# Two attentions and two expert stages on one core: the order of the projections' products, and the place where the experts' rows are cleared

### What is the reference?

```python
# 1: attention A, 2: experts, 3: attention B, 4: experts; B, T, D = 8, 1024, 256, all f32
def attention_a(x, Wq, Wk, Wv, Wo, E):       # 16 heads of 16; keys and values in 4 groups
    q = (x @ Wq.T) ; k = (x @ Wk.T) ; v = (x @ Wv.T)          # split into heads, k and v repeated
    scores = einsum('bhqd,bhkd->bhqk', q * 0.25, k)
    bias = einsum('bhqd,kqd->bhqk', q * 0.25, E[clip(k - q, -127, 127) + 127])
    return softmax(scores + bias) @ v @ Wo.T                  # heads joined before Wo

def attention_b(x, ...):                     # 16 heads of 16, biases, no relative term
    return softmax((x @ wq.T + bq) . (x @ wk.T + bk) * 0.25) @ (x @ wv.T + bv) @ wo.T + bo

def ffn(x, w_router, w_gate, w_up, w_down):  # 32 experts, top 1, 320 rows each
    probs = softmax(x @ w_router) ; top1 = argmax(probs)
    pos = rank of the token in its expert ; accepted = pos < 320
    buf = zeros(32 * 320 + 1, 256).at[slot].set(x)            # rows that no token takes stay zero
    y = (silu(buf @ w_gate) * (buf @ w_up)) @ w_down          # by expert
    return x + where(accepted, y[slot] * gate, 0)

x = x + attention_a(layernorm(x)) ; x = x + ffn(layernorm(x))
x = x + attention_b(layernorm(x)) ; x = x + ffn(layernorm(x))
```

### Which lines change?

In `project`, TensorE's `multiply` keeps the values' products and the queries' and keys' products become steps of their own, with the turning of the next chunk between the queries' and the keys'. ScalarE's `first_parts` is split in the same way, with the copy of the next chunk between. Both projections use this. The zeros for `expert_in` are no longer stored in project A but in attention A, 640 KB every 32 windows, from a smaller tile of zeros that is read five times over; the 129 KB for `relative_rows` stay in project A.

```diff
--- before.py
+++ after.py
@@ -297,15 +297,13 @@
 
                 def clear_rows(c, half, b):
 
-                    zeros, zeroed, buf, rel_rows = clear
-                    rows = buf.rearrange("(b h p r) d -> b h p (r d)", b=B, h=2, p=P)
-                    sp.dma_start(rows[b, half], zeros[:, 0:rows.shape[3]]).then_inc(zeroed, 16)
+                    zeros, zeroed, rel_rows = clear
                     left = rel_rows.rearrange("a (b s) p c -> a b p s c", b=B)[half, b, :, :, 0:P + 1]
                     sp.dma_start(left, zeros[:, 0:2 * (P + 1)].rearrange("p (s c) -> p s c", s=2)).then_inc(zeroed, 16)
 
                 chunks(sp, ([(2, load)] if A else []) + [(0, store)] + ([(0, clear_rows)] if clear else []))
                 if clear:
-                    sp.wait_ge(clear[1], 2 * 16 * 2 * B)
+                    sp.wait_ge(clear[1], 16 * 2 * B)
                 for m in range(M):
                     sp.wait_ge(s["parts_out"][m], 16 * 2 * B * (2 if A and m > 1 else 1))
                 for half in range(2):
@@ -365,13 +363,16 @@
                     wait(act, s["v_mm"], c - 1)
                     nc.scalar.copy(xT[:, half, :, :], pT[:, :, :]).then_inc(s["xt_ready"], 1)
 
-                def first_parts(c, half, b):
-                    for m, (prod, rows, scale, col) in enumerate(tensors):
-                        act.wait_ge(s["qf"], M * c + (m + 1))
-                        wait(act, s["parts_out"][m], (2 * b + half) * (32 if A and m > 1 else 16))
-                        nc.scalar.copy(parts[0:rows, m, 0, :], full[0:rows, m, :]).then_inc(s["q1"], 1)
-
-                chunks(act, [(1, root), (0, first_parts), (1, copy)])
+                def first_parts(first, past):
+                    def step(c, half, b):
+                        for m in range(first, past):
+                            rows = tensors[m][1]
+                            act.wait_ge(s["qf"], M * c + (m + 1))
+                            wait(act, s["parts_out"][m], (2 * b + half) * (32 if A and m > 1 else 16))
+                            nc.scalar.copy(parts[0:rows, m, 0, :], full[0:rows, m, :]).then_inc(s["q1"], 1)
+                    return step
+
+                chunks(act, [(1, root), (0, first_parts(0, 2)), (1, copy), (0, first_parts(2, M))])
 
             @block.gpsimd
             def _(pool):
@@ -415,14 +416,20 @@
                             last = nc.tensor.matmul(pV[:, t, :], xT[:, half, d, t * P:(t + 1) * P],
                                                     wvT[:, d, :], start=(d == 0), stop=(d == 1))
                     last.then_inc(s["v_mm"], 1)
-                    wait(pe, s["qf"], M * c)
-                    for k, (wT, at, rows) in enumerate(products):
-                        for d in range(2):
-                            last = nc.tensor.matmul(pR[k][0:rows, :], wT[:, d, at:at + rows],
-                                                    xT[:, half, d, :], start=(d == 0), stop=(d == 1))
-                        last.then_inc(s["mm"], 1)
-
-                chunks(pe, [(0, multiply), (1, turn)])
+
+                def products_of(first, past):
+
+                    def step(c, half, b):
+                        wait(pe, s["qf"], M * c)
+                        for k in range(first, past):
+                            wT, at, rows = products[k]
+                            for d in range(2):
+                                last = nc.tensor.matmul(pR[k][0:rows, :], wT[:, d, at:at + rows],
+                                                        xT[:, half, d, :], start=(d == 0), stop=(d == 1))
+                            last.then_inc(s["mm"], 1)
+                    return step
+
+                chunks(pe, [(0, multiply), (0, products_of(0, 2)), (1, turn), (0, products_of(2, len(products)))])
     give_back()
 
 
@@ -507,7 +514,7 @@
     give_back()
 
 
-def attend(nc, kind, Q, K, V, OV, RD, emb, RR, MD, identF, residual=None):
+def attend(nc, kind, Q, K, V, OV, RD, emb, RR, MD, identF, residual=None, clear=None):
 
 
 
@@ -664,13 +671,23 @@
                     sp.dma_start(RD[body].rearrange("q h (a t) -> (q h a) t", t=SUMS),
                                  inv[:, body % 2, :]).then_inc(s["rd_out"], 16)
 
+                def clear_rows(g):
+
+                    zeros, zeroed, buf = clear
+                    part = g // (UNITS * WIN // (2 * B))
+                    sp.dma_start(buf.rearrange("(b p r) d -> b p r d", b=2 * B, p=P)[part],
+                                 zeros[:, 0:D].unsqueeze(1).broadcast_to([P, E * CAP // (2 * B * P), D])).then_inc(zeroed, 16)
+
                 if residual:
                     sp.dma_start(bo[:, :], residual[1].rearrange("(a n) -> a n", a=1)
                                  .broadcast_to([P, D])).then_inc(s["bias_row"], 16)
                 windows([(24, WIN, load_queries), (20, 2 * WIN, load_keys), (14, 2 * WIN, load_values)]
                         + ([(LEAD_REL - 1, 1, store_relative), (LEAD_REL - 3, 1, load_relative)] if A else [])
                         + [(LEAD_TURN - 1, WIN, store_max), (LEAD_TURN - 2, WIN, load_max), (-WIN - 2, WIN, store_out),
-                           (-BODY * WIN - 5, BODY * WIN, load_sums), (-BODY * WIN - 11, BODY * WIN, store_inverse)])
+                           (-BODY * WIN - 5, BODY * WIN, load_sums), (-BODY * WIN - 11, BODY * WIN, store_inverse)]
+                        + ([(0, UNITS * WIN // (2 * B), clear_rows)] if clear else []))
+                if clear:
+                    sp.wait_ge(clear[1], 2 * 16 * 2 * B)
                 for k in range(2):
                     sp.wait_ge(s["od_out"][k], 16 * UNITS // 2)
                 sp.wait_ge(s["rd_out"], 16 * UNITS // BODY)
@@ -1397,7 +1414,7 @@
         gate, gidx = sb("gate", [P, NT]), sb("gidx", [P, NT], U32)
         s, give_back = semaphores(nc, "id_zero id_one")
         once = ExitStack()
-        zeros = once.enter_context(nc.sbuf_tensor("zeros", [P, CAP * E * D // P // (2 * B)], F32))
+        zeros = once.enter_context(nc.sbuf_tensor("zeros", [P, 2 * (P + 1)], F32))
         clearing, clearing_done = semaphores(nc, "zeroed")
         with nc.Block() as block:
             @block.gpsimd
@@ -1418,10 +1435,11 @@
               "r": w_router}
         we = {"gate": w_gate, "up": w_up, "down": w_down}
 
-        project(nc, "A", x, None, wa, Q, KA, VA, identF, clear=(zeros, clearing["zeroed"], BUF, RR))
+        project(nc, "A", x, None, wa, Q, KA, VA, identF, clear=(zeros, clearing["zeroed"], RR))
+        attend(nc, "A", Q, KA, VA, OV, RD, emb, RR, MD, identF,
+               clear=(zeros, clearing["zeroed"], BUF))
         clearing_done()
         once.close()
-        attend(nc, "A", Q, KA, VA, OV, RD, emb, RR, MD, identF)
         X = sb("X", [P, NT, D])
 
         moved = [ctx.enter_context(nc.semaphore(f"moved{k}")) for k in range(MOVES)]
```

### What does the profiler show before the change?

One profiled execution on the slowest core, in us unless ns is written; L12 is line 12 of the kernel. 1 busy time (PEld: TensorE's weight loads), 2 busy tenths in 40 slices (PEclk: granted clock), 3 DMA queues, 4 the chain that ended last, 5 costly groups with the idle time before them and its releaser, 6 DMA issues. The chain is left out here.

```text
span 4849.3 us, 86388 instructions
## 1 busy us (share of the span) xinstructions
PE 4284.8 (88%) x30186; PEld 2269.7 (47%) x30186; DVE 3417.9 (70%) x7327; ACT 2918.7 (60%) x5516; POOL 1412.3 (29%) x1694
## 2 busy tenths in 40 slices
PE   7679999999999999968797859999999999965991
PEld 4345555555555555537464533333333333345661
DVE  5477777777777777737123869999999999935223
ACT  2247777777777777746111216888888888844110
POOL 3334444444444444416101851000000000016005
PEclk9769999999999999988898978999999999987996
DMA  6678888888888888836453762222222222233654
GB/s 207 213 234 261 263 269 253 263 261 267 264 260 263 271 252 260 260 104 206 148 178 117 275 197 53 69 63 65 69 67 67 63 65 69 51 116 105 182 177 153
DMA packets 589469, 846.55 MB, mean 175 GB/s; under 512 B 67896, under 2 KB 467248, under 8 KB 589081
## 3 DMA queue, kind: packets, MB, share of 16 engines
q1 hardware_dynamic: 576792, 808.74, 54.9%
q0 software_dynamic: 12288, 32.80, 2.2%
HBM read 466.57 MB, written 375.41 MB: 174 GB/s over the span
## 5 line engine op out<-in xcount | busy, mean ns | idle before, releaser
L893 ACT ACTIVATE Aa_probs<-Aa_pE 128x512 f32<-128x512 f32 x2048 | 1120.8, 605 | 446.3 <-PE Aa_pE L714 400.8
L818 DVE TENSOR_REDUCE Ba_nm<-Ba_pM 128x1 f32<-128x1024 f32 x1024 | 1236.1, 1221 | 88.9 <-PE Ba_pM L737 80.7
L893 ACT ACTIVATE Ba_probs<-Ba_pE 128x512 f32<-128x512 f32 x2048 | 1119.7, 595 | 195.2 <-PE Ba_pE L691 67.1
L821 DVE TENSOR_REDUCE Aa_mpart<-Aa_pM 128x1 f32<-128x512 f32 x1024 | 704.0, 688 | 384.1 <-PE Aa_pM L749 372.4
L749 PE MATMUL Aa_pM<-Aa_ks,Aa_qs 62*128 62x512 f32 (+3 forms) x2688 | 839.9, 397 | 5.6 <-DVE Aa_mpart L828 2.2
L737 PE MATMUL Ba_pM<-Ba_ks,Ba_qs 62*128 62x512 f32 x2048 | 757.9, 451 | 47.7 <-DMA Ba_ks<-kb_parts 44.0
L691 PE MATMUL Ba_pE<-Ba_qs,Ba_ks 64*128 64x512 f32 x2048 | 747.4, 444 | 0.0
L777 PE MATMUL Ba_pO<-Ba_probs,Ba_vals 128*32 128x256 f32 x8192 | 655.0, 391 | 60.2 <-ACT Ba_osb L914 59.8
L699 PE MATMUL Aa_pE<-Aa_qs,Aa_ks 64*128 64x512 f32 (+3 forms) x2048 | 648.2, 376 | 4.5 <-DMA Aa_qs<-maxima 2.8
L699 PEld LDWEIGHTS Aa_pE<-Aa_qs,Aa_ks 64*128 64x128 f32 x2048 | 336.2, 184 | 509.3 <-ACT Aa_probs L893 493.5
L777 PE MATMUL Aa_pO<-Aa_probs,Aa_vals 128*32 128x512 f32 x4096 | 545.8, 605 | 9.6 <-ACT Aa_probs L893 6.9
(11 more groups left out here) (247 smaller groups left out, 5032.0 us busy)
## 6 DMA issues: line engine op xcount, KB each, us to landing
Aa_bias<-relative_rows SPq DMA_DIRECT2D x512, 384.0 KB, 5.7
relative_rows<-Aa_relsb SPq DMA_DIRECT2D x512, 382.0 KB, 5.4
Aa_qs<-q_parts SPq DMA_DIRECT2D x384, 64.0 KB, 3.6
Aa_ks<-ka_parts SPq DMA_DIRECT2D x192, 128.0 KB, 5.9
Ba_qs<-q_parts SPq DMA_DIRECT2D x384, 64.0 KB, 2.3
Ba_ks<-kb_parts SPq DMA_DIRECT2D x192, 128.0 KB, 4.4
q_parts<-Ap_parts SPq DMA_DIRECT2D x32, 512.0 KB, 2.8
attended<-Aa_osb SPq DMA_DIRECT2D x64, 256.0 KB, 6.5
```

The costliest lines, as they stand in the source:

```text
L818: nc.vector.reduce_max(nm[:, u % 2, at:at + 1], both, AX.X, negate=True).then_inc(s["max_free"], 1)
L821: nc.vector.reduce_max(mpart[:, u % 2, at, 0:1], first, AX.X).then_inc(s["max_free"], 1)
L893: nc.scalar.activation(probs[:, g % 2, HEADS[n], :], pE[:, at_ring["s", g, n] % RING, :], ACT.Exp).then_inc(s["pe_free"], 1)
```

### How long did it take before?

| what | us |
|---|---|
| median of 3 runs | 4859.62 |
| the profiled execution, its own time | 4851.05 |
| its span in the profile | 4849.3 |
| TensorE busy (PE) | 4284.8 (88%) |
| VectorE busy (DVE) | 3417.9 (70%) |
| ScalarE busy (ACT) | 2918.7 (60%) |
| GpSimd busy (POOL) | 1412.3 (29%) |

### Faster or slower?

The kernel now needs 0.85% less time.

The changed kernel took 4818.15 us (median of 4 runs, 4812.90 to 4829.63) against 4859.57 us before. The ratio is 0.9915, with a 95% interval from 0.9897 to 0.9934, so the kernel became 0.85% faster, 41 us by the medians.

A forecast was written before the change was run, and what follows sets the result against it. TensorE was taken to set the pace in both projections, with project B held by its loop after the change; 4859.6 - 22 (project A) + 10 (project B) + 3 (zeros) gave 4851 us, range 4836 to 4867 us.

The forecast's parts named there:

- I put a chunk at about 9.7 us against 11.2 us now: Project A: keys' products fill TensorE's 2.12 us hole during the copy; about 22 us gained over 15 chunks.
- if the low clock stays: Project A: if the granted clock remains low, the gain is nearer 10 us than 22 us.
- Project A is not held by the DMA: Project A: 0.64 MB of about 3 MB a chunk leave the stage, so the DMA's limit does not prevent the gain.
- Project B loses, by the loop of combine, norm, turning, keys' products and scaling: Project B: the loop takes 13.7 us a chunk against 12.99 us, losing about 10 us over 14 chunks.
- The zeros in attention A, 3 us allowed: Attention A: 10.5 MB of zeros, 16 stores of 2 us on the DMA, with 3 us allowed as their cost.
- The strongest way to the other side: Project A gains only 10 us at low clock, zeros delay attention A's relative rows by 12 us: 4872 us.
- The sum: Whole kernel: 4859.6 - 22 (project A) + 10 (project B) + 3 (zeros in attention A), so 4851 us.

The follow-up runs named there:

- the kernel with the holes: The changed kernel with TensorE's and ScalarE's order of before, so only the zeros are moved to attention A: 4855.49 us, 0.9983 of the kernel before.

### Why was the prediction right in part, and wrong in its number?

The forecast was 4851 us, with a range from 4836 to 4867 us; measured were 4818.15 us.

**The main cause of the gain.** TensorE had a hole of 2.12 us in each chunk of project A, between the turning and the values' products, and in seven chunks in a row its granted clock fell for a part of the chunk from 2.4 to 1.2 GHz: there the values' products took up to 3.68 us instead of 2.00 us, and a chunk took 12.2 to 13.8 us instead of 10.4 or 10.5 us. The new order puts the keys' products into the hole, which shrinks to 0.33 us, and the clock stays at full speed from 20 to 160 us. From the first to the last values' product project A went from 182.9 to 140.6 us. A kernel that kept the old order and filled the hole with a product that nobody reads kept the clock at 1.00 and was 27.4 us shorter in project A, and 35 us faster in all, than the same kernel without that product. Against the kernel before that stage is 24.2 us shorter (158.7 against 182.9 us), and that is the clock's part of the gain. Whether it is the length of the hole or TensorE's busy share that counts, no run separates. The remaining 18.1 us, from 158.7 to 140.6 us, come from doing useful work in the hole: the chunk went from 10.4 or 10.5 us at the full clock to 8.9 to 9.3 us.

**The step that failed: "I put a chunk at about 9.7 us against 11.2 us now", 22 us over 15 chunks.** The hole and what fills it were right, and the term was half its size: 42.3 us by the trace. Both numbers of the step were off. The chunk of before was not 11.2 us on average but 12.1 us: one first chunk of 13.2 us, seven of 10.4 or 10.5 us at the full clock and seven of 12.2 to 13.8 us in which the clock fell. Over 15 chunks that is 13 us; how the 11.2 us came about stays open. And the chunk afterwards was not 9.7 us, which the forecast gave without a sum, but 9.3 us on average, another 7 us. Behind this stands the clock. The forecast gave 10 us "if the low clock stays", which leaves 12 us of its 22 for the clock; measured were 18.1 us from the work in the hole and 24.2 us from the clock. It took the low clock as something that might stay, and did not ask whether the hole that the change fills was what lowered it.

**Project A is not held by the DMA: right, with a reservation.** With the zeros moved and the order old, the stage did not get shorter (186.1 us). With the order changed and the zeros left in, it took 151.2 us at a DMA share of 0.98 to 1.00, which is 10.6 us more than with both. So the move matters only with the order, and the forecast was right to count it with the reordering and not apart. The DMA is not out of the way afterwards: at a share of 0.88 to 0.92 the norm waited for its input rows in ten chunks, up to 0.8 us and 5.2 us in all.

**Project B loses, by the loop of combine, norm, turning, keys' products and scaling: right in mechanism, 15.3 us against "about 10 us".** With the old order in project B alone the kernel took 4806.12 us and project B 200.3 us instead of 215.2. With the turning moved behind the third of four products, so that one product instead of two stands in the loop, it took 200.7 us. The forecast had a turn of the loop at 13.7 us; the fourteen after the first chunk took 14.18 us on average against 12.99 us before, 16.7 us in all, and the first chunk was 1.3 us shorter. Two things were missing. The multiplication that starts the combine took 2.31 or 2.32 us in six of ten chunks, where the forecast had 1.62 us; by the traces it waits for a subtraction on GpSimd (see the last section). At the full clock such a turn took 14.04 to 14.11 us. And the loop leaves TensorE a hole of 1.54 to 2.69 us before the turning, behind which the clock fell in four chunks of 15.56 to 15.81 us. Each of these was followed by a short turn of 12.95 to 13.34 us with a multiplication of 1.22 to 1.54 us, so that by these turns the four falls cost about 3 us net, an estimate (115.5 us for the eight turns against 8 x 14.04).

**The zeros in attention A, 3 us allowed: none seen.** Attention A took 1809.9 us before and 1810.6 us after from its first to its last output product, at a DMA share of 0.86 before and 0.88 after from 300 to 1200 us. The strongest way to the other side, 12 us of delay there and a low clock that stays in project A, did not happen.

**The sum.** By the forecast's terms -22 + 10 + 3 = -9 us; by the two traces -42.3 + 15.3 + 0.7 = -26.3 us in the same three stages and -31.1 us in all. The medians lie 41 us apart; the profiled execution of the kernel before, 4851.05 us, was faster than all its timed ones (4854.26 us and more), and the other 10 us were not traced. Of the 33 us between forecast and measurement, 20 us are project A's term and 10 us this difference; the rest are smaller ones, and that project B lost 5 us more than forecast hid a part of the miss.

The Trainium skill, in "TensorE: Matmul & The Clock Gate", Part 1, says that a block sets the clock to 1.2 or 2.4 GHz by how busy TensorE has been recently, and that the phase in which it looks is not tied to the kernel. The traces agree with the first: the idle product alone brought the granted clock in project A from 0.74 to 0.76 in the windows from 60 to 120 us up to 1.00. The second fits, but no run tests it: the ten runs of the kernel with the holes spread over 23 us, with a granted clock over the whole execution from 0.941 in the fastest to 0.937 in the slowest, where the four with the idle product lie within 2.6 us, all at 0.945.

### What carries over to other kernels?

Where a stage's granted clock is below 1.00 in some windows, look for the idle time on TensorE ahead of the slow matmuls before pricing a change: filling that hole can give back the hole and the clock, as in project A, and opening one elsewhere can cost both, as in project B. Take the average time of a chunk apart by the granted clock, and check it against the starts of the first and the last chunk: here 11.2 us stood for 12.1 us, which was made of 10.4 and 13.8 us. A product that nobody reads, put into the hole, is a cheap experiment that prices the clock by itself. When work is put between a turning and what followed it, write down the loop that each engine's order now closes: here the same order helped the projection whose norm is short (4.5 us) and hurt the one whose combine and norm take 8.2 us.

### What did the runs show of the hardware that was not expected?

- A hole of about 2.1 us in each chunk of 10.4 or 10.5 us was harmless for the first chunks of project A (clock 1.00 from 20 to 60 us and from 160 to 200 us), and in the same kernel went with a clock at half for part of each of the seven chunks between. In the four kernels whose holes in project A are at most 0.58 us (the changed one, the two that differ from it in project B alone, and the one with the idle product) the clock did not fall there between 40 and 160 us. With the order alone changed, the late input rows left ten holes of 0.30 to 1.59 us before the turnings from 50 to 140 us at a clock of 1.00; the next one, 2.05 us long, was followed by a turning of 1.42 us instead of 1.09 us, and that window is at 0.91.
- Project B in the old order has a hole of 1.53 us in each chunk and the clock stays (1.00 from 2660 to 2840 us). In the new order it has holes of 1.54 to 2.69 us, and the clock fell behind four of them, all of 2.63 or 2.69 us (0.91 to 0.98 in five of eight windows of 20 us from 2660 to 2820 us). Behind those of up to 1.92 us it did not, nor behind five of 2.32 to 2.69 us. So within the chunks of both projections, in all seven traces, the clock fell behind no hole under 2 us, and behind longer ones in part of the cases.
- The same multiplication of 128x1024 elements on VectorE took from 1.21 to 2.36 us, and what GpSimd is doing when it starts accounts for it. In 54 of these multiplications, in project B of the seven kernels, a subtraction of GpSimd was running with more than 0.14 us to go, and every one of them took what was left of that subtraction and 1.08 or 1.09 us more: at 2803.00 us of the kernel before 0.54 us were left and it took 1.62 us, at 2760.59 us of the changed kernel 1.23 us were left and it took 2.31 us. The other way round, where GpSimd's next subtraction began just behind the multiplication, as in most chunks of the kernel with project B in the old order, the multiplication took 1.22 or 1.23 us and the subtraction 2.31 to 2.33 us instead of 1.27 us. Two multiplications that started within 0.01 us of a subtraction took 2.35 and 2.36 us. The Trainium skill, in "SBUF — State Buffer", says that VectorE and GpSimd hold a shared pair of ports for a whole instruction and that the other waits. The traces agree in both directions; no run took GpSimd's work away, so the cause is read from the traces and not shown by an experiment.
